# Early-fusion transformer block: the small operations of the feed-forward norms rearranged between GpSimd and VectorE

## The diff under test

GpSimd no longer computes `var1`, `root1`, the two products with `wscale`, `q1`, `dq1`, `fac2`, `root2` and `both2` in their old form. VectorE computes `q1` (a reciprocal), `dq1`, an inverse of `ms2` and `both2`, whose square root GpSimd takes as `dq2`. The weights' scales are folded into `wroot` once. In GpSimd's step the norms of tokens of group i+2 stand first, then the squares of group i, then its factors; the hidden step on VectorE waits for both operations on the squares.

```diff
             def norms_of_tokens(g):
-                var = mvC[:, g * CGRP:g * CGRP + CGRP, 1]
                 pool.wait_ge(aggrC_done, g * CGRP + CGRP)
                 own_wait(pool)
-                nc.gpsimd.tensor_scalar(floor1[:, g], var, LN_RMS * FLOOR, LN_REST * FLOOR, ALU.mult, ALU.add
-                                        ).then_inc(norm_step, 1)
-                nc.gpsimd.tensor_scalar(var1[:, g], var, LN_RMS, LN_REST, ALU.mult, ALU.add).then_inc(norm_step, 1)
-                pool.wait_ge(norm_step, g * 5 + 2)
+                nc.gpsimd.tensor_scalar(floor1[:, g], mvC[:, g * CGRP:g * CGRP + CGRP, 1], LN_RMS * FLOOR, LN_REST * FLOOR,
+                                        ALU.mult, ALU.add).then_inc(norm_step, 1)
+                pool.wait_ge(norm_step, g * 3 + 1)
                 nc.gpsimd.tensor_tensor(sd1[:, g], floor1[:, g], halfpos[:], ALU.pow).then_inc(norm_step, 1)
-                nc.gpsimd.tensor_tensor(root1[:, g], var1[:, g], halfneg[:, 0:CGRP], ALU.pow).then_inc(norm_step, 1)
-                pool.wait_ge(norm_step, g * 5 + 4)
-                nc.gpsimd.tensor_scalar(fac1[:, g], root1[:, g], wscale[:, 0:1], None, ALU.mult).then_inc(norm_step, 1)
-
-            def scales_of_tokens(g):
-                pool.wait_ge(m1_done, g + 1)
-                own_wait(pool)
-                nc.gpsimd.tensor_tensor(q1[:, g], m1[:, g], lessone[:], ALU.pow).then_inc(q1_ready, 1)
-                pool.wait_ge(norm_step, g * 5 + 5)
-                nc.gpsimd.tensor_tensor(dq1[:, g], m1[:, g], fac1[:, g], ALU.mult).then_inc(dq1_ready, 1)
+                nc.gpsimd.tensor_tensor(fac1[:, g], floor1[:, g], halfneg[:, 0:CGRP], ALU.pow).then_inc(norm_step, 1)
 
             def squares_of_hidden(g):
...
                 nc.gpsimd.tensor_scalar(ms2[:, g], sums_of, 1.0 / DFF, RMS_EPS, ALU.mult, ALU.add).then_inc(ms_step, 1)
+
+            def factors_of_hidden(g):
                 pool.wait_ge(m2_done, g + 1)
                 own_wait(pool)
                 nc.gpsimd.tensor_tensor(q2[:, g], m2[:, g], halfneg[:, 0:CGRP], ALU.pow).then_inc(q2_ready, 1)
-
-            def factors_of_hidden(g):
-                pool.wait_ge(ms_step, g * 2 + 2)
-                nc.gpsimd.tensor_tensor(fac2[:, g], ms2[:, g], halfneg[:, 0:CGRP], ALU.pow).then_inc(dq2_step, 1)
-                pool.wait_ge(q2_ready, g + 1)
-                nc.gpsimd.tensor_tensor(root2[:, g], m2[:, g], q2[:, g], ALU.mult).then_inc(dq2_step, 1)
-                pool.wait_ge(dq2_step, g * 4 + 2)
-                nc.gpsimd.tensor_tensor(both2[:, g], root2[:, g], fac2[:, g], ALU.mult).then_inc(dq2_step, 1)
-                pool.wait_ge(dq2_step, g * 4 + 3)
-                nc.gpsimd.tensor_scalar(dq2[:, g], both2[:, g], wscale[:, 1:2], None, ALU.mult).then_inc(dq2_step, 1)
+                pool.wait_ge(both2_done, g + 1)
+                nc.gpsimd.tensor_tensor(dq2[:, g], both2[:, g], halfpos[:], ALU.pow).then_inc(dq2_ready, 1)
 
             def norms(i):
-                if is_group(i + 1, 1):
-                    scales_of_tokens(i + 1)
-                if is_group(i):
-                    squares_of_hidden(i)
                 if is_group(i + 2, 1):
                     norms_of_tokens(i + 2)
                 if is_group(i):
+                    squares_of_hidden(i)
                     factors_of_hidden(i)
 
-            pool.wait_ge(weights_step, W1_STEPS)
             norms_of_tokens(0)
-            scales_of_tokens(0)
             stage_c(norms)
...
             def step_of_tokens(g):
                 dve.wait_ge(peak1_done, g + 1)
-                dve.wait_ge(norm_step, g * 5 + 3)
+                dve.wait_ge(norm_step, g * 3 + 3)
                 nc.vector.scalar_tensor_tensor(out=m1[:, g], in0=peak1[:, g], scalar=1.0 / 127.0, in1=sd1[:, g], op0=ALU.mult,
                                                op1=ALU.max).then_inc(m1_done, 1)
+                dve.wait_ge(m1_done, g + 1)
+                nc.vector.reciprocal(q1[:, g], m1[:, g]).then_inc(q1_ready, 1)
+                nc.vector.scalar_tensor_tensor(out=dq1[:, g], in0=m1[:, g], scalar=wroot[:, 0:1], in1=fac1[:, g], op0=ALU.mult,
+                                               op1=ALU.mult).then_inc(dq1_ready, 1)
...
             def step_of_hidden(g):
                 dve.wait_ge(peak2_done, g * CGRP + CGRP)
-                dve.wait_ge(ms_step, g * 2 + 1)
+                dve.wait_ge(ms_step, g * 2 + 2)
                 nc.vector.scalar_tensor_tensor(out=m2[:, g], in0=peaksq[:, g * CGRP:g * CGRP + CGRP], scalar=1.0 / 127.0 ** 2,
                                                in1=floor2[:, g], op0=ALU.mult, op1=ALU.max).then_inc(m2_done, 1)
+                nc.vector.reciprocal(inv2[:, g], ms2[:, g]).then_inc(inv2_done, 1)
+                dve.wait_ge(m2_done, g + 1)
+                dve.wait_ge(inv2_done, g + 1)
+                nc.vector.scalar_tensor_tensor(out=both2[:, g], in0=m2[:, g], scalar=wroot[:, 1:2], in1=inv2[:, g], op0=ALU.mult,
+                                               op1=ALU.mult).then_inc(both2_done, 1)
...
             link(nc.vector.reciprocal(winv[:], wscale[:]))
+            link(nc.vector.tensor_scalar(wroot[:, 0:1], wscale[:, 0:1], FLOOR ** 0.5, None, ALU.mult))
+            link(nc.vector.tensor_tensor(wroot[:, 1:2], wscale[:, 1:2], wscale[:, 1:2], ALU.mult))
```

More of the change, by code:

```diff
@@ L165 @@
 FOLD_STEPS = MEMSETS + NT + 7
-W1_STEPS = FOLD_STEPS + 2 + 3
+W1_STEPS = FOLD_STEPS + 4 + 3
 W2_STEPS = W1_STEPS + 4
@@ L234, in early_fusion_kernel @@
         halfpos = sb("halfpos", [P, CGRP])
-        lessone = sb("lessone", [P, CGRP])
         idx_sb = sb("idx_sb", [P, TXT_TILES], I32)
@@ L254, in early_fusion_kernel @@
         winv = sb("winv", [P, 2])
+        wroot = sb("wroot", [P, 2])
         shared = sb("shared", [P, SHARED])
@@ L329, in early_fusion_kernel @@
         sumsq, peaksq = sb("sumsq", [P, CT]), sb("peaksq", [P, CT])
[L330 to L333, removed]
+        floor1, sd1, fac1, peak1, m1, q1, dq1 = (sb(name, [P, CG, CGRP]) for name in (
+            "floor1", "sd1", "fac1", "peak1", "m1", "q1", "dq1"))
+        ms2, inv2, floor2, m2, q2, both2, dq2 = (sb(name, [P, CG, CGRP]) for name in (
+            "ms2", "inv2", "floor2", "m2", "q2", "both2", "dq2"))
         idx_loaded, gathered = sem("idx_loaded"), sem("gathered")
@@ L380, in early_fusion_kernel @@
         squared, peak2_done, ms_step, m2_done = sem("squared"), sem("peak2_done"), sem("ms_step"), sem("m2_done")
-        q2_ready, dq2_step, w_ready = sem("q2_ready"), sem("dq2_step"), sem("w_ready")
+        q2_ready, dq2_ready, w_ready = sem("q2_ready"), sem("dq2_ready"), sem("w_ready")
+        inv2_done, both2_done = sem("inv2_done"), sem("both2_done")
         x2T_done, x2T_copied, down_done, out_done = sem("x2T_done"), sem("x2T_copied"), sem("down_done"), sem("out_done")
@@ L693, in _ @@
             nc.gpsimd.memset(halfpos[:], 0.5).then_inc(const_late, 1)
-            nc.gpsimd.memset(lessone[:], -1.0).then_inc(const_late, 1)
             def rstd_group(o, mv, ve, rs, tiles):
@@ L711, in _ @@
             nc.gpsimd.tensor_tensor(g2sq[:], g2b[:], g2b[:], ALU.mult).then_inc(squares_of_g2, 1)
-            pool.wait_ge(const_late, 4)
+            pool.wait_ge(const_late, 3)
             def three_parts(step, whole, rest, parts):
@@ L1179, in output @@
                 g, k = divmod(n, CGRP)
-                dve.wait_ge(dq2_step, g * 4 + 4)
+                dve.wait_ge(dq2_ready, g + 1)
                 dve.wait_ge(down_done, n + 1)
```

## What the kernel has to compute

```python
def rmsnorm(x, g):
    return x * jax.lax.rsqrt(jnp.mean(x * x, axis=-1, keepdims=True) + 1e-6) * g
def act_quant(x):
    scale = 127.0 / jnp.clip(jnp.max(jnp.abs(x), axis=-1, keepdims=True), 1e-05, None)
    return jnp.clip(jnp.round(x * scale), -128.0, 127.0) / scale
def weight_quant(w):
    scale = 1.0 / jnp.clip(jnp.mean(jnp.abs(w)), 1e-05, None)
    return jnp.clip(jnp.round(w * scale), -1.0, 1.0) / scale
def bitlinear(x, w, g):
    return act_quant(rmsnorm(x, g)) @ weight_quant(w).T
x = layernorm(h)
h = h + bitlinear(gelu(bitlinear(x, w1, g1)), w2, g2)     # 192 -> 768 -> 192
```

## Baseline

| what | value |
|---|---|
| median of 3 runs | 1312.03 us (1305.69 to 1312.18) |
| profiled execution | 1308.51 us, span 1306.7 us |
| PE busy | 1143.6 us, 88% |
| VectorE (DVE) busy | 1015.5 us, 78% |
| ScalarE (ACT) busy | 789.7 us, 60% |
| GpSimd (POOL) busy | 376.0 us, 29% |
| the chain that ended last | PE 63%, DVE 15%, POOL 11%, issue 5%, ACT 4% |

### One profiled run, no edit

One profiled execution on the slowest core, in us unless ns is written; L12 is line 12 of the kernel. 1 busy time (PEld: TensorE's weight loads), 2 busy tenths in 40 slices (PEclk: granted clock), 3 DMA queues, 4 the chain that ended last, 5 costly groups with the idle time before them and its releaser, 6 DMA issues.

```text
span 1306.7 us, 39328 instructions
## 1 busy us (share of the span) xinstructions
PE 1143.6 (88%) x15183; PEld 761.5 (58%) x15183; DVE 1015.5 (78%) x2186; ACT 789.7 (60%) x1595; POOL 376.0 (29%) x1054
## 2 busy tenths in 40 slices
PE   3488999989999999999999999999988777876775
PEld 3467888864555555555555555555544555655554
DVE  7653645548998989988998898988848887888874
ACT  0031212222888887888888888888846766665774
POOL 1000101011121121211212122121105677775673
PEclk9688999996999999999999999999987988887978
DMA  7246787651322403224042240422301021220100
GB/s 240 62 48 211 202 217 228 199 165 38 71 58 47 88 23 74 62 44 88 22 80 55 49 84 22 84 52 75 84 9 41 19 72 53 59 67 13 50 28 28
DMA packets 83295, 104.94 MB, mean 80 GB/s; under 512 B 18184, under 2 KB 71081, under 8 KB 81035
## 3 DMA queue, kind: packets, MB, share of 16 engines
q1 hardware_dynamic: 83026, 102.39, 30.9%
q0 software_dynamic: 96, 0.20, 0.0%
HBM read 64.03 MB, written 37.81 MB: 78 GB/s over the span
## 4 chain that ended last, share of the span: by engine, by line
PE 63%; DVE 15%; POOL 11%; issue 5%; ACT 4%; DMA 1%; POOLq 0%; DVEq 0%; ACTq 0%
PE psum L1477 20%; PE psum L1448 12%; PE psum L1298 9%; DVE blocks L1070 4%; PE psum L1319 4%; PE psum L1454 3%; PE psum L1409 3%; DVE textmax L1059 2%; POOL sd L769 2%; PE psum L1325 2%; PE psum L1386 2%; POOL dq L801 2%; DVE ks L959 2%; PE psum L1392 2%; POOL root L770 1%
## 5 line engine op out<-in xcount | busy, mean ns | idle before, releaser
L932 ACT ACTIVATE shared<-psum 128x512 f32<-128x512 f32 x960 | 505.8, 583 | 137.4 <-PE psum L1454 112.2
L1070 DVE TENSOR_REDUCE blocks<-psum 128x4 f32<-128x512 f32 (+1 forms) x768 | 423.4, 617 | 51.7 <-PE psum L1409 51.7
L1448 PE MATMUL psum<-qs,ks 51*128 51x512 bf16 (+7 forms) x1728 | 328.0, 280 | 9.6
L1477 PE MATMUL psum<-shared,vs 128*9 128x160 f32 (+8 forms) x6144 | 283.9, 295 | 0.0
L1409 PE MATMUL psum<-ks,qs 51*128 51x512 bf16 (+1 forms) x960 | 223.5, 323 | 7.0 <-DVE textmax L1059 6.6
L1454 PE MATMUL psum<-below,halves 64*128 64x64 bf16 (+3 forms) x1920 | 206.8, 195 | 0.0
L1448 PEld LDWEIGHTS psum<-qs,ks 51*128 51x128 bf16 x1728 | 128.5, 94 | 130.1 <-ACT shared L932 82.6
L1298 PE MATMUL psum<-shared 128*128 128x192 f32 x768 | 138.5, 339 | 40.6 <-DVE shared L979 27.2
L1477 PEld LDWEIGHTS psum<-shared,vs 128*9 128x9 f32 x6144 | 131.1, 90 | 73.2 <-issue 49.7
L1454 PEld LDWEIGHTS psum<-below,halves 64*128 64x128 bf16 x1920 | 149.4, 95 | 26.0 <-issue 0.7
L1298 PEld LDWEIGHTS psum<-shared 128*128 128x128 f32 x768 | 131.7, 200 | 41.9 <-DVE shared L979 27.8
(11 more groups left out here) (158 smaller groups left out, 1922.4 us busy)
## 6 DMA issues: line engine op xcount, KB each, us to landing
shared<-in_xT SPq DMA_DIRECT2D x16, 1536.0 KB, 8.6
context<-av SPq DMA_DIRECT2D x96, 118.1 KB, 1.9
qs<-q_parts SPq DMA_DIRECT2D x96, 99.0 KB
ks<-k_parts SPq DMA_DIRECT2D x96, 99.0 KB
embedded<-shared SPq DMA_DIRECT2D x16, 384.0 KB, 9.1
shared<-embedded SPq DMA_DIRECT2D x8, 768.0 KB, 5.3
q_parts<-shared SPq DMA_DIRECT2D x16, 288.0 KB, 2.7
k_parts<-shared SPq DMA_DIRECT2D x16, 288.0 KB, 3.6
```

Source lines behind the costliest of these rows:

```text
L932: nc.scalar.activation(w32[:, n * BANK:n * BANK + CHUNK_W[n]], s2P[(seq * NS2 + n) % RING3][:, 0:CHUNK_W[n]], ACT.Exp).then_inc(exp_done, 1)
L1070: nc.vector.tensor_reduce(blocks[:, x, at:at + many], by_block[:, 0:many], AX_X, ALU.max, negate=True).then_inc(s1_read, 1)
L1448: last = mm(place[:, at:at + w], kk[:, keys], q[:, P * j + a:P * j + a + w], start=True, stop=True, skip_group_check=True)
L1477: last = mm(place, value, mine, start=j == (NT if c == 0 else NT - 1), stop=True, skip_group_check=True)
```

## On the chip

The edit cost 1.8% of the run time.

The changed kernel took 1334.99 us (median of 4 runs, 1331.2 to 1337.87) against 1312.11 us for the kernel before: 22.9 us more, ratio 1.0184 with a 95% interval of 1.0142 to 1.0226. Its profiled execution has a span of 1329.4 us against 1306.7 us.

A forecast was written before the change was run, and what follows sets the result against it. The feed-forward loop through three engines was taken to bound the kernel: 10.35 + 0.8 + 4.3 = 15.45 us a group against 13.08, +46 us over 20 groups, some 3 us back; 1312 + 43 = 1355 us, 8 in 10 between 1337 and 1370.

The forecast's parts named there:

- the wait and where it comes from: VectorE stops before the hidden step of group i while GpSimd computes norms of group i+2, in 20 of 22 groups.
- the old pause: VectorE's wait for ScalarE's squares, late through GpSimd's inverse: 2.73 us a group, which should go.
- the length of the new wait: Before VectorE's hidden step: five GpSimd operations, 3.65 us, plus hand-overs and gaps, about 4.3 us a group.
- two smaller terms: On VectorE, per group: 2.73 us of waiting for ScalarE's squares goes, and four tiny operations add 0.8 us.
- one group of 13.08 us: Three token tiles, from hidden step at 1226.69 to 1239.77, in the kernel before; forecast to become 15.45 us.
- VectorE's added operations: Four tiny operations on VectorE, three of them behind a wait, estimated at 0.8 us a group.
- The 3 us that the last groups were to give back: In the last groups, a shorter GpSimd chain for the output factor saves some 3 us.

## Review

### Why the prediction was right in direction and wrong in size

**The main cause of the measured outcome is the new order on GpSimd.** The norms of the tokens of group i+2 cannot start before VectorE's last variance of that group, which VectorE gives directly before its hidden step of group i (`m2`), and with the new order that step waits behind them. VectorE stands still for 2.81 us in each of 20 groups and for 0.43 us in each of the last two, 57.1 us in all. The table has the two halves of the change, each alone and together; the kernel before took 1310.62 us beside the experiments and 1312.11 us beside the changed kernel.

| | old order | new order |
|---|---|---|
| old arithmetic | 1310.62 us | 1333.78 us |
| new arithmetic | 1269.47 us | 1334.99 us |

The new order put alone into the old kernel makes it 23 us slower, as slow as the whole change. The new arithmetic alone makes it 41 us faster.

**Right: the wait and where it comes from.** The prediction read from the code of both engines that VectorE would stop in front of the hidden step, and summed five GpSimd operations for its length. With one more root added to just that stretch the kernel took 1349.3 us, 14 us more; with an even longer addition to GpSimd elsewhere in the group it took 1334.57 us, no more than without.

**Right: the old pause goes, though it is not the new arithmetic alone that takes it away.** The prediction said that VectorE's pause for ScalarE's squares would go, as the inverse `q1` no longer waits for GpSimd. The pause fell from 40.3 us to 5.0 us in all. With the new arithmetic and the old order it was 1.3 us, so the arithmetic is enough; but with the new order and the old arithmetic it fell to 6.4 us as well. Which of the operations taken off GpSimd frees the pause was not tried one by one.

**Wrong: the length of the new wait, the step that failed.** The prediction took 4.3 us, measured were 2.81 us. It had used the durations that GpSimd's operations showed in the old kernel: 1.50 us for the root, 0.93 for the inverse root, 0.76 for the first scalar operation. There the root and the scalar operation had wide VectorE instructions beside them. In the new place VectorE by definition stands still, and root, inverse root and scalar operation took 0.85, 0.85 and 0.20 us. The added root shows that this is the neighbour's doing: 1.63 us beside VectorE's 768-column scaling, 0.85 us with VectorE waiting. Five operations at their undisturbed lengths are 2.3 us, and with the gaps and hand-overs that gives the 2.81 us. The Trainium skill, page "SBUF — State Buffer", section "Who interferes with whom", says that a VectorE instruction with two SBUF inputs contends with a GpSimd instruction that reads SBUF. The scaling has two such inputs, and the trace agrees in this.

**Wrong too: two smaller terms, which pull in opposite directions.** The prediction let the pause that goes be worth 2.73 us a group, from one group of 13.08 us that it took as typical. In the 19 intervals that still have norms of a later group, the mean group was 13.87 us long before the change, and VectorE's waits other than the new one fell from 45.1 to 7.5 us, 1.98 us a group. VectorE's added operations were estimated at 0.8 us; its busy time grew from 215.3 to 222.3 us, 0.37 us a group, as several of them overlap their neighbours in the records.

| us a group | predicted | measured |
|---|---|---|
| new wait | +4.3 | +2.81 |
| old pauses that go | -2.73 | -1.98 |
| VectorE's added operations | +0.8 | +0.37 |
| group | +2.4 | +1.21 |

The wait alone was worth 30 us too much over 20 groups, the added operations 9 us too much, and the pause 15 us the other way. The 3 us that the last groups were to give back came about: the last two intervals and the end after them took 2.8 us less. So the forecast of 1355 us was 20 us too high, and the time fell 2 us below the range of 1337 to 1370 us; that it came so near is in part the luck of errors that offset each other.

**What the prediction did not ask.** It treated order and arithmetic as one sum. They are not additive: the order costs 23 us with the old arithmetic and 65.5 us with the new one. With the old arithmetic it brought VectorE 65.0 us of waiting in front of the hidden step, but VectorE's other waits fell from 52.2 to 11.8 us, which fits that the engines it used to wait for catch up while it stands still. With the new arithmetic and the old order these other waits were only 4.4 us, so there was next to nothing left behind which the new wait could hide.

### What to carry to other kernels

When operations on a helper engine are moved, read both engines' orders together: what does the first operation now wait for, and what does the main engine do right after giving it? An operation whose input is the main engine's last result must not stand ahead of one that the main engine needs next. When a change has two halves, time each alone: here one half is 41 us faster, and the other hides it. And a duration read while a neighbour was busy does not hold where that neighbour waits; take it from an instance that ran under the new conditions, or bound it by the shortest such instance in the trace (this root had one of 0.857 us among 22).

### What the runs showed of the hardware that was not expected

GpSimd's powers of 128x3 values are lengthened by VectorE's instruction in a regular way. In the kernel with the old order and the new arithmetic, these rows of the timeline show it:

```profile
1090.19 1.01 DVE L1162 SCALAR_TENSOR_TENSOR shared<-shared,q,g2b 128x768 f32<-128x768 f32 x1
1090.63 1.29 POOL L768 TENSOR_TENSOR fac<-floor,halfneg 128x3 f32<-128x3 f32 x1
...
1091.45 1.01 DVE L1162 SCALAR_TENSOR_TENSOR shared<-shared,q,g2b 128x768 f32<-128x768 f32 x1
...
1091.89 1.28 POOL L783 TENSOR_TENSOR dq<-both,halfpos 128x3 f32<-128x3 f32 x1
```

Each of these powers began within a scaling and ended 0.71 or 0.72 us after the scaling did (1091.92 after 1091.20, 1093.17 after 1092.46), as if it read its input only then. The added root of 1.64 us, in the kernel that has it beside the scaling, ended 0.70 us after its scaling (1104.26 after 1103.56), though it had begun near that scaling's start. The scaling itself did not suffer: its median was 1.01 us in every kernel, and the one at 1091.45 took 1.01 us although it began while a power was under way. The Trainium skill, page "SBUF — State Buffer", section "Who interferes with whom", says of such pairs: "Issue order, not op shape, decides who blocks." By that the scaling should lose time where a power was started before it; here only GpSimd was seen to lose time. The measurement decides, and why it is so is left open.

TensorE's granted clock, the mean over a stretch of its two levels of 2.4 and 1.2 GHz as a share of the higher one, moved too. Over the stretches of hidden steps it was 0.85 before the change, 0.82 after it and 0.97 with the old order and the new arithmetic. TensorE stood idle for 70.7, 89.4 and 61.8 us in them. From 0.85 to 0.82 its busy time grew by only 0.6 us (216.2 to 216.9 us), so the clock is not what made the changed kernel slower. At 0.97, with nearly the same matmuls, it was busy for 184.3 us. How much of the 65.5 us that gave back was not tried; VectorE was busy for 236.4 of 246.1 us there, so the end was no longer TensorE's to set.
